# Joining three program blocks into one per engine, with a later store, an earlier weight split and a last head joined out of PSUM

**Trace summary.** How to read it: one execution, slowest core, us unless ns; L and a number is a source line. 1 busy time by engine, 2 the same in 40 slices (tenths; PEclk the granted TensorE clock), 3 DMA queues, 4 the chain that set the end, 5 groups by cost and what they waited for, 6 DMA issues and landing times.

```text
span 2443.1 us, 49672 instructions
## 1 busy us (share of the span) xinstructions
PE 2359.3 (97%) x15265; PEld 1264.5 (52%) x15564; DVE 1796.2 (74%) x3023; ACT 1447.0 (59%) x2480; POOL 1522.3 (62%) x1309
## 2 busy tenths in 40 slices
PE   7999989999999999999999999999999999999995
PEld 3444444444555555555555555555555555555553
DVE  8677653656777777777777777777777777777777
ACT  6345423224666666666666666666666666666663
POOL 3344335575666777766666676677776666666663
PEclk9999999999999999999999999999999999999998
DMA  8001010000332222222222222222222222222233
GB/s 258 23 24 30 26 26 1 26 17 33 82 67 60 59 66 66 69 63 63 68 59 61 65 63 66 59 59 68 66 68 64 64 66 59 61 64 63 66 85 120
DMA packets 347493, 151.18 MB, mean 62 GB/s; under 512 B 296096, under 2 KB 317600, under 8 KB 346944
## 3 DMA queue, kind: packets, MB, share of 16 engines
q1 hardware_dynamic: 345344, 146.52, 24.3%
q10 hardware_dynamic: 2112, 4.19, 0.5%
HBM read 75.13 MB, written 8.40 MB: 34 GB/s over the span
## 4 chain that ended last, share of the span: by engine, by line
PE 73%; DVE 1%; issue 1%; ACT 0%; SPq 0%; DMA 0%; DVEq 0%
PE bank L2015 46%; PE bank L2007 26%; DVE y_sum L1875 0%; DVE y_sum L2000 0%; SPq L1419 0%; ACT y_sum L1003 0%; DMA kT_lo<-region 0%; DVE y_sum L1021 0%; DVE x_sb L1849 0%; DVE x_sb L1024 0%; PE bank L2163 0%; DVE x_sb L1866 0%; DVE bank L1831 0%; ACT region L1601 0%; DVE region L1812 0%
## 5 line engine op out<-in xcount | busy, mean ns | idle before, releaser
L1875 DVE TENSOR_TENSOR y_sum<-bank,y_sum 128x512 f32<-128x512 f32 x496 | 333.5, 683 | 91.5 <-PE bank L2007 91.5
L2007 PE MATMUL bank<-ow_hi,x_sb 128*128 128x512 f16 x1024 | 388.9, 380 | 12.0 <-DVE y_sum L1875 7.4
L2015 PE MATMUL bank<-xnT_hi,w_lo 128*128 128x512 f16 x1024 | 388.1, 379 | 6.6
L1508 POOL TENSOR_TENSOR region<-region 128x512 bf16<-128x512 f32 x128 | 161.7, 1263 | 370.8 <-ACT region L1630 370.8
L2015 PE MATMUL bank<-xnT_hi,w_hi 128*128 128x512 f16 x1024 | 388.1, 379 | 3.5 <-PEq L1032 1.8
L2015 PE MATMUL bank<-xnT_lo,w_hi 128*128 128x512 bf16 x898 | 340.3, 379 | 0.0
L2015 PE MATMUL bank<-xsum_hi,w_lo 128*128 128x512 f16 x768 | 291.9, 380 | 5.0
L2015 PE MATMUL bank<-xsum_hi,w_hi 128*128 128x512 f16 x768 | 292.1, 380 | 0.2 <-ACT region L1601 0.2
L860 POOL TENSOR_TENSOR w_lo<-w_stage,w_hi 128x1792 bf16<-128x1792 f32 x64 | 229.8, 3591 | 78.2 <-ACT w_hi L856 78.1
L2015 PE MATMUL bank<-xsum_lo,w_hi 128*128 128x512 bf16 x673 | 256.1, 380 | 0.0
L1601 ACT ACTIVATE region<-bank 128x512 f32<-128x512 f32 x256 | 152.7, 597 | 162.9 <-PE bank L2015 162.9
(11 more groups left out here) (258 smaller groups left out, 5869.3 us busy)
## 6 DMA issues: line engine op xcount, KB each, us to landing
w_stage<-proj_w_dram SPq DMA_DIRECT2D x128, 256.0 KB, 2.8
ow_stage<-out_w_dram SPq DMA_DIRECT2D x32, 256.5 KB, 2.7
w_stage<-w_dram SPq DMA_DIRECT2D x24, 224.0 KB, 2.6
x_spill<-x_sb SPq DMA_DIRECT2D x4, 1024.0 KB, 4.1
x_sb<-x_dram SPq DMA_DIRECT2D x3, 1024.0 KB, 11.2
region<-gate_q_dram SPq DMA_DIRECT2D x5, 512.0 KB, 10.1
region<-up_q_dram SPq DMA_DIRECT2D x5, 512.0 KB, 9.3
region<-down_q_dram SPq DMA_DIRECT2D x5, 512.0 KB, 4.4
```

Source lines behind the costliest of these rows:

```text
L1508: nc.gpsimd.tensor_tensor(k_lo[:, b, half(n)], k_f[:, half(n)], k_hi[:, b, half(n)], ALU.subtract).then_inc(k_lo_done, 1)
L1875: nc.vector.tensor_tensor(yt, bank[C_BANK[n % 2]][:], yt, ALU.add).then_inc(y_done, 1)
L2007: mm = nc.tensor.matmul(out, w, a, start=start and n == 0, stop=stop and n == len(pairs) - 1)
L2015: mm = nc.tensor.matmul(out[:], w, a, start=n == 0 and not onto, stop=n == len(pairs) - 1, skip_group_check=onto)
```

**Timings so far.**

| what | value |
|---|---|
| time, median of 3 (lowest, highest) | 2444.3 us (2442.31, 2445.22) |
| the profiled execution: time, span | 2444.89 us, 2443.1 us |
| TensorE busy in the span | 2359.3 us (97%) |
| VectorE, ScalarE, GpSimd busy | 1796.2, 1447.0, 1522.3 us |
| chain that ended last | 73% matmuls, 72% on the two lines of the third phase |
| 345 to 350 us: TensorE busy, granted clock | 0.00 of 5 us, 0.50 |
| 350 to 355 us: the same | 4.67 of 5 us, 0.60 |
| 620 to 625 us: the same | 1.39 of 5 us, 0.87 |
| 625 to 630 us: the same | 5.00 of 5 us, 0.50 |
| 360 to 600 us, the second phase, in stretches of 10 us | TensorE busy 9.1 to 10.0 us where looked at |
| 2435 to 2443 us: TensorE busy, DMA busy share, bytes moved | 0.00 us, 0.91, 338 GB/s |

**Task.**

```
x = L0_attn_x                                   # 2 x 1024 tokens of 512
xn = layernorm(x)
x = x + L0_attn(xn) + L0_ffn(xn)                # layer 0: softmax over 16 x 16 scores of a token; low-rank + quantized ffn
xn = layernorm(x)
x = x + L1_attn(xn) + L1_ffn(xn)

# L1_ffn: routing weights are the sum of the two largest of 8 logits
logits = xn @ gate_w;  routing = sum(top_k(logits, 2))
h = relu(xn @ up_w) ** 2;  shared = h @ down_w
out = layernorm(shared + (xn @ fc1_w @ expert_w) * routing @ fc2_w) * gamma + beta

# L1_attn: 32 heads of 128; linear attention with a decayed state, chunk by chunk of the sequence
q, k, v = silu(xn @ qkv_w.T);  o = intra(q, k, v) + inter(q * q_decay, state)
state = state * block_decay + (k * k_decay).T @ v
o = norm_w * o * rsqrt(mean(o * o) + eps)       # over all heads of a token
out = (sigmoid(xn @ gate_w.T) * o) @ out_w.T    # summed over the heads
```

**Patch.** The three blocks become one: each phase now returns its five programs, and one block calls them one after the other on each engine, with waits on single events where the blocks' ends stood. The routing weights are loaded and split in layer 0. In the feed-forward, the last norm's moments, factors and tiles are placed some steps later between the first up-products. The store of the last four rows of the layer's input comes behind the transposes of values and keys of the first odd iteration. At the end, the last head's output products go to eight banks and are joined straight from PSUM with the scaled sum on VectorE; the sum of squares of batch 0 is taken earlier, and ScalarE with GpSimd scale and add three tiles of batch 0 instead of eight. The loops of the phases stay as they were. The diff is cut to this, with changes of indentation left out.

```diff
 (build)
+            with nc.Block() as block:
...
+                @block.tensor
+                def _(pe):
+                    layer0.tensor(pe)
+                    ffn1.tensor(pe)
+                    attn1.tensor(pe)
 (layer 0: SyncE, GpSimd)
+                sp.dma_start(route_f[:], t["route_w"]).then_inc(w_in, 16)
...
             block_of_tokens(0)
+        pool.wait_ge(w_in, 112)
+        nc.gpsimd.tensor_copy(route_hi[:], route_f[:]).then_inc(route_split, 1)
+        pool.wait_ge(route_split, 1)
+        nc.gpsimd.tensor_tensor(route_lo[:], route_f[:], route_hi[:], ALU.subtract).then_inc(route_split, 1)
             with pool.Fori(1, NBLK) as j:
                 block_of_tokens(j)
 (feed-forward of layer 1)
-    TILES_AT = {o: (o - 1,) for o in range(1, 1 + TPB)}
+    TILES_AT = {o: (o - 3,) for o in range(3, 3 + TPB)}
-            sp.dma_start(route_f[:], t["route_w"]).then_inc(in1, 16)
+        sp.wait_ge(lat_mm, 1)
+        sp.wait_ge(*x0_done)
...
-            norm.act_sqrt(act, LAST)
+        act.wait_ge(*x0_done)
...
+                if isinstance(j, int) and o == 1:
+                    norm.act_sqrt(act, LAST)
...
-            norm.dve_moments(dve, LAST)
-            norm.dve_factors(dve, LAST)
...
+                    if o == 1:
+                        dve.wait_ge(*att0_added)
+                        norm.dve_moments(dve, LAST)
+                    if o == 2:
+                        norm.dve_factors(dve, LAST)
...
-                    pe.wait_ge(route_split, 2)
+                pe.wait_ge(*route_split)
...
+            if isinstance(j, int):
+                pe.wait_ge(*x0_done)
                 up_part(range(OT1 // 2))
 (attention: SyncE)
                 turn_values(i - 1, 0, 1)
                 turn_keys(i - 1, 1)
+            if after_start(i):
+                sp.wait_ge(x1_done, NT)
+                spill.store(sp, NBLK - 1)
...
             even(0, 0, after=False)
-            sp.wait_ge(x1_done, NT)
-            spill.store(sp, NBLK - 1)
             odd(1, 0)
...
-            parts = ((0, 0, 4), (1, 0, 2), (1, 2, 2), (1, 4, 2), (0, 4, 4), (1, 6, 2))
+        pairs = [(1, NTB - SCALED0 + n + 2, NTB + n, NTB + n + 2) for n in range(0, NTB, 2)]
+        parts = [(1, NTB - SCALED0, SCALED0, NTB)] + pairs[:-1] + [(0, SCALED0, 0, SCALED0)] + pairs[-1:]
 (attention: GpSimd; SCALED0 = 3, LAST_OUT = 6, 0, 1, 3, 4, 5, 7, 2)
-            for n in range(NTB):
+        pool.wait_ge(rms_step, RMS_STEP0 + 2 * RMS_STEPS + NTB)
+        for n in range(SCALED0):
                 pool.wait_ge(y_scaled, n + 1)
                 nc.gpsimd.tensor_tensor(y[:, n, :], y[:, n, :], x1_tile(0, n), ALU.add).then_inc(out_ready[0], 1)
 (attention: VectorE)
             for n in range(2, 5):
                 add_out(a - 1, 0, n)
+        rms_variance(0)
             states(a, 0)
             add_out(a - 1, 0, 5)
             states_lo(a, 0)
+        rms_factors(0)
...
-            rms_variance(0)
-            add_out(a, 1, 0)
-            rms_factors(0)
-            for n in range(1, 4):
-                add_out(a, 1, n)
+        for i in range(SCALED0, NTB):
+            scaled_and_added(i, x1_tile(0, i)).then_inc(out_ready[1], 1)
             rms_variance(1)
-            add_out(a, 1, 4)
             rms_factors(1)
-            for n in range(5, NOUT):
-                add_out(a, 1, n)
...
             for n in range(NTB):
+            scaled_and_added(NTB + n, x1_tile(1, n)).then_inc(rms_step, 1)
+        for n in range(NTB):
+            dve.wait_ge(rms_step, steps + n + 1)
+            dve.wait_ge(c_done, NOUT * a + n + 1)
                 i = NTB + n
-                nc.vector.scalar_tensor_tensor(y[:, i, :], y[:, i, :], small[:, 5, i:i + 1], x1_tile(1, n),
+            nc.vector.scalar_tensor_tensor(y[:, i, :], bank[LAST_OUT[n]][:], small[:, 5, i:i + 1], y[:, i, :],
                                                ALU.mult, ALU.add).then_inc(out_ready[1], 1)
 (attention: TensorE)
             product_6(0, 0, UA)
+        pe.wait_ge(*ffn1_summed)
             product_1(0, 0, UB, 0)
...
-            for n in range(1, 6):
+        for n in range(1, 4):
+            output(a - 1, n, head)
+        sum_squares(0)
+        for n in range(4, 6):
                 output(a - 1, n, head)
...
-            sum_squares(0)
-            for n in range(3):
-                output(a, n, head)
+            group(bank[LAST_OUT[n]][:], passes(g_hi[:, ts], g_lo[:, ts], hw.ow_hi[:], hw.ow_lo[:])).then_inc(c_done, 1)
+
+        for n in range(4):
+            last_output(n)
             sum_squares(1)
-            for n in range(3, NOUT):
-                output(a, n, head)
+        for n in range(4, NOUT):
+            last_output(n)
```

More of the change, by code:

```diff
@@ L8 @@
 from contextlib import ExitStack
+from dataclasses import dataclass
 import numpy as np
@@ new lines, in scalar, with stack_part, block_of_tokens @@
+    def scalar(act):
+        def stack_part(j, i, b):
+            wait(act, xa_done, 2 * j + (2 if i == 2 else 1))
+            wait(act, (gl_done, ul_done, dl_done)[i], (OT0, OT0, TPB)[i] * j)
+            rows = stack_rows[i][0]
+            nc.scalar.activation(stack[i][rows], bank[b][rows], ACT.Copy, scale=LR).then_inc(stack_hi, 1)
+        norm.act_sqrt(act, 0)
+        norm.act_rows(act, 0, 0)
+        for i in range(TPB):
+            if i + 1 < TPB:
+                norm.act_rows(act, 0, i + 1)
+            norm.act_hi(act, 0, i)
+        act.wait_ge(scale_done, 2)
+        def block_of_tokens(j):
+            stack_part(j, 0, XA)
+            stack_part(j, 1, XA)
+            for o in range(OT0 + 1):
+                n, stats_group, tiles = inserted(j, o)
+                for tile in tiles:
+                    n.act_rows(act, *tile)
+                if o < OT0:
+                    wait(act, gm_done, upto(j, o))
+                    wait(act, s_done, upto(j, o - 2))
+                    nc.scalar.activation(g[:, o % 2, :], bank[o % 2][:], ACT.Copy,
+                                         scale=w0["scale"][:, 0, o:o + 1]).then_inc(gs_done, 1)
+                    wait(act, um_done, upto(j, o))
+                    wait(act, h_done, upto(j, o - 2))
+                    nc.scalar.activation(u[:, o % 2, :], bank[2 + o % 2][:], ACT.Copy,
+                                         scale=w0["scale"][:, 1, o:o + 1]).then_inc(us_done, 1)
+                for tile in tiles:
+                    n.act_hi(act, *tile)
+                if o >= 1:
+                    wait(act, g_done, upto(j, o - 1))
+                    wait(act, h_lo_done, upto(j, o - 3))
+                    nc.scalar.activation(s[:, (o - 1) % 2, :], g[:, (o - 1) % 2, :], ACT.Silu).then_inc(s_done, 1)
+                if stats_group is not None:
+                    n.act_sqrt(act, stats_group)
+            stack_part(j, 2, HA)
+            wait(act, score_done, j + 1)
+            nc.scalar.activation(prob[:], prob[:], ACT.Exp, scale=QD ** -0.5).then_inc(exp_done, 1)
+        block_of_tokens(0)
+        with act.Fori(1, NBLK) as j:
+            block_of_tokens(j)
@@ new lines, in tensor, with split_products, project_qkv, block_of_tokens @@
+    def tensor(pe):
+        def split_products(out, pairs):
+            for n, (w, a) in enumerate(pairs):
+                mm = nc.tensor.matmul(out, w, a, start=(n == 0), stop=(n == len(pairs) - 1))
+            return mm
+        def project_qkv(part):
+            if part == 0:
+                pe.wait_ge(w48_done, 2)
+                pe.wait_ge(norm.lo_done, NT)
+            n = NT // 2
+            for i in range(part * n, (part + 1) * n):
+                tok = slice(i * P, (i + 1) * P)
+                at = (i - part * n) * 3 * QD
+                mm = split_products(bank[QKV_BANK[part]][:, at:at + 3 * QD], [p for k in range(KT) for p in passes(
+                    xnT_hi[:, k, tok], xnT_lo[:, k, tok], w48_hi[:, k, :], w48_lo[:, k, :])])
+            mm.then_inc(qkv_done, 1)
+        pe.wait_ge(id_done, 2)
+        for i in range(TPB):
+            norm.pe_turn(pe, 0, i)
+        pe.wait_ge(norm.lo_done, TPB)
+        def block_of_tokens(j):
+            first = isinstance(j, int)
+            tok = ds(j * BLK, BLK)
+            xh = [xnT_hi[:, k, tok] for k in range(KT)]
+            xl = [xnT_lo[:, k, tok] for k in range(KT)]
+            Ah, Al = w0["A_hi"], w0["A_lo"]
+            if first:
+                pe.wait_ge(chunk_done, A_READY)
+            wait(pe, scaled_done, TPB * j - 1 if not first else 0)
+            split_products(bank[XA][:], [p for k in range(KT) for p in passes(
+                Ah[:, k * P:(k + 1) * P], Al[:, k * P:(k + 1) * P], xh[k], xl[k])]).then_inc(xa_done, 1)
+            for o in range(OT0):
+                rows = slice(o * P, (o + 1) * P)
+                if o == 0:
+                    wait(pe, scaled_done, TPB * j)
+                if o == 1:
+                    wait(pe, xl_done, TPB * j)
+                if first and o % 2 == 0:
+                    pe.wait_ge(chunk_done, GATE_READY[o // 2])
```

(269 more changed lines are left out.)

2235 lines of the change are left out of this document (972 added, 1263 removed).

**After the run.** Change in run time: -0.92%.

The kernel takes 2422.34 us (median of 4, 2422.18 to 2422.42) against 2444.76 us for the kernel before beside it (2442.31 to 2447.58). The ratio is 0.9908, 95% interval 0.9894 to 0.9922: 22.4 us less. The profiled execution took 2422.42 us, its span is 2420.6 us, 22.5 us under the span of before.

The account below looks back on a forecast made before the run. TensorE, 97% busy, was taken to bound the kernel; gains of 10 us (first boundary), 6 us (second) and 4 us (end) sum to 20 us off 2444.3, or 2424 us, range 2416 to 2434 us.

Parts of the forecast that it names:

- TensorE bounds the kernel: Whole kernel: TensorE 97% busy, so gain comes only where it stands or runs at lower clock: two phase boundaries and end.
- the strongest way to a slower kernel: Attention loop: engines enter in another phase, each of 31 passes takes 1 us longer, ending at 2455 us; chance slower 0.03.
- First boundary: Layer 0 to feed-forward: 10 us of 10.5 taken back, from TensorE's 8.55 us stand and 2.0 us of lower clock.
- the clock of 0.60 from 350 to 355 us: Lower clock behind the first boundary's wait, put at 5 x 0.40 = 2.0 us of loss.
- Second boundary: Feed-forward to attention: 6 us, from the block's end (1.8), a shorter wait for turned keys and most of 2.5 us half clock.
- the wait that would remain: Second boundary: the 3.6 us wait for turned keys should shrink to about 1 us.
- End: Behind the last products: VectorE done at about 2434 instead of 2436.9 us, last store about 5 us more; 4 us gain.
- the delay ahead of them: End: some 1.5 us of batch 0's small steps moved ahead of VectorE's last work.

**Why the prediction was right, and where its terms were off.**

The main cause of the 22.4 us is at the end of layer 0, where about 10 us were won. TensorE had finished there at 341.56 us and stood until 350.11 us, since the block ended only when its slowest engine did, and that was GpSimd, whose last four additions ended at 349.75 us. With the block's end put back alone TensorE's wait of 8.55 us came back, and the half clock behind it, which made the feed-forward 1.8 us longer. That kernel took 2433.11 us (beside 2441.25 us for the kernel before) against 2422.34 us for the changed one (beside 2444.76 us). With one wait for those additions in place of the block's end it took 2432.57 us. So it is the wait, and not the making of blocks, that cost.

*TensorE bounds the kernel, and the gain comes from where it stands or runs at the lower clock: two boundaries and the end.* Right. The loop between them takes 56.67 us a pass in both kernels, and the lead over 30 passes goes from 18.91 to 18.92 us. That the engines would settle in another phase and lose 1 us in each pass, the strongest way to a slower kernel, did not come about.

*First boundary: forecast 10 us, since TensorE would no longer stand for GpSimd nor restart at the lower clock.* The lead of the changed kernel grew by 11.54 us. The distance between the two products fell by 8.71 us (9.15 to 0.44), and the feed-forward itself took 2.83 us less (235.47 to 232.64 us). The prediction had 2.0 us of that, the clock of 0.60 from 350 to 355 us. Left out was that the clock can drop where TensorE does not wait. It did so, for some 3 us each time, in two later token blocks before (0.84 from 470 to 480 us, 0.83 from 530 to 540 us), and in only one after (0.83 from 520 to 530 us). That is about 1.7 us which no part of the change aims at, and so luck. It was partly paid back by the norm's first tile, now later in the feed-forward: TensorE is busy for 4.35 of the 5 us from 355 us on. Three more traces have this boundary as changed: one with a single drop has a feed-forward of 232.6 us, two with two drops 234.3 and 234.4 us. Compared at the same number of drops, the change is worth 9.8 us here (two in each) or, with the block's end put back alone, 10.5 us (one in each); the rest is how the drops fell.

The Trainium skill, in TensorE: Matmul & The Clock Gate, section "What's actually happening", says that "the default state is throttled, and activity releases the throttle". The restart in the trace of before agrees: the granted clock is 0.50 from 345 to 350 us, where TensorE stands, the matmuls are 0.43 us apart from 350.11 us on, and 0.22 us apart from 354.17 us on.

*Second boundary: forecast 6 us, for the block's end and for transposes that no longer stand behind the store.* The lead grew by 7.15 us. The block's end was 1.95 us of it, for which the prediction had 1.8 us; put back alone, it made the distance 2.16 us instead of 0.21 us and changed nothing behind it. The store's order was the other 5.20 us: the store of the layer's last input rows waited for sums that end at 616.81 us, and stood in the queue ahead of transposes whose values were ready at 611.04 us. SyncE's queue before:

```profile
616.84 0.33 SPq L955 DMA_DIRECT2D x_spill<-x_sb  x1
617.21 1.98 SPq L1419 DMA_TRANSPOSE x_sb<-v_hi  x1
```

With the store put back alone, TensorE waited 3.6 us for the turned (transposed) keys again, the clock was 0.58 in the 5 us around that wait, and 5.06 us were lost. The term that was mis-sized is the wait that would remain: the prediction left about 1 us of the 3.6 us for the keys, and that wait vanished, and with it all of the half clock. Against it TensorE's other short waits of this stage rose from 2.2 to 2.8 us. How much the half clock costs differs between traces: with both blocks' ends, the store and the old end put back the keys were waited for 3.6 us too, but the clock was 0.73 from 625 to 630 us where it was 0.50 before, and from the attention's first product to the group of 12 small products in the first loop pass it was 58.68 us, not 59.89 us. So the order of the store is worth 4.0 to 5.2 us, and a part of the 1.2 us above the forecast is a long stretch of half clock in the trace of before.

*End: forecast 4 us, for less work of VectorE behind the last products.* It gave 3.6 us, and two errors in it nearly cancel. What VectorE does there was sized well: the five scalings of batch 0 took 3.39 us (3.5 predicted), the small steps of batch 1 1.9 us (2), the eight scalings and eight joins 10.66 us (11), together some 0.6 us less than forecast. Too small was the delay ahead of them, put at 1.5 us for the small steps of batch 0 that moved ahead. Counted from the last such group of small products in the loop (2376.06 us before, 2357.15 us after), VectorE had its last gated values done 39.56 us later in the kernel before and 42.13 us later in the changed one: 2.6 us of delay. Of this 1.4 us is a delay of TensorE's last attention products, whose lead fell from 18.91 to 17.50 us: TensorE's own sums of squares of batch 0, 16 narrow matmuls, now come ahead of them (lead 17.93 us behind these), and it then waits 2.22 us instead of 1.79 us for an addition to `y_sum`. The other 1.2 us is a fall of the granted clock to half among these products (0.90 from 2390 to 2395 us, 0.76 from 2395 to 2400 us), which no part of the change aims at: two other traces with the new end have no such fall, and there the delay is 1.4 us. The kernel before had such a fall too (0.66 from 2415 to 2420 us), so it weighs little in the difference. VectorE ended 2.9 us earlier in its own frame, as predicted, and the last store ended 5.5 us behind it, not 5 us (6.2 us before). Over eight traces, three with the old end and five with the new one, the new end is 3.2 us shorter, and as much without any such fall (65.5 and 65.7 us against 62.3 us).

Part of the old end's length was VectorE against GpSimd. The small steps on 128x8 values took 1.18 to 1.28 us each while GpSimd added tiles, and take 0.17 us each in the new end, where GpSimd waits until VectorE has scaled:

```profile
2422.91 0.17 DVE L160 TENSOR_TENSOR small<-small 128x8 f32<-128x8 f32 x1
2423.10 3.71 POOL L1594 TENSOR_TENSOR y_sum<-y_sum,xnT_hi 128x512 f32<-128x512 f32 x3 [3.28 <-ACT y_sum L1790]
2423.11 1.28 DVE L162 TENSOR_TENSOR small<-small 128x8 f32<-128x8 f32 x1
2424.43 1.19 DVE L164 TENSOR_SCALAR small<-small 128x8 f32<-128x8 f32 x1
```

These are lines of the kernel before: the step ahead of GpSimd's additions takes 0.17 us, the ones beside them 1.2 us, about one GpSimd addition each. The Trainium skill, in SBUF — State Buffer, section "SBUF: two separate sides", calls the port pair that VectorE and GpSimd share an exclusive lock, held for a whole instruction. These rows agree: 1.2 us is what one GpSimd addition takes there (3.71 us for three).

The sum forecast was 20 us and the measured one 22.4 us, of which 1.5 us came in at the first boundary, by the missing drop of the clock, 1.2 us at the second, and the end was 0.4 us the other way. The places and causes of the gain were those forecast; luck has a part in the sizes, by the drops of the clock.

**What to carry to other kernels.**

Where phases follow one another in blocks, look at each boundary for the engine that sets the time and ask which of the others it stands for: here four additions on GpSimd, which the next products did not need, cost 8.5 us and the clock behind it another 2 us. SyncE's queue worked in the order of the program here, so a store that waits for late data is to stand behind transfers whose data are ready, if somebody waits for those: that was worth 4 to 5 us. Put each part back alone, and compare distances between landmarks in the traces: they told 2 us apart where the times of one kernel spread over up to 8.7 us.

**What the runs showed of the hardware that was not expected.**

The granted clock also fell on a TensorE that did not wait. In the second phase it fell just behind the routing products, 48 matmuls with only 8 columns each, in two token blocks of before and in one of after. Stretches of 1 us of the kernel before (start:end length, busy time of TensorE, weight loads, VectorE, ScalarE and GpSimd, granted clock, DMA share, GB/s):

```profile
532.00:533.00 1.00, 1.00 (x29) 0.77 (x26) 0.96 (x3) 0.47 (x1) 1.00 (x2) 1.00 0.00 0
533.00:534.00 1.00, 1.00 (x17) 0.77 (x14) 0.95 (x2) 1.00 (x3) 1.00 (x2) 1.00 0.00 0
534.00:535.00 1.00, 1.00 (x13) 0.76 (x14) 0.00 (x0) 1.00 (x2) 0.92 (x3) 0.96 0.00 0
535.00:536.00 1.00, 0.78 (x2) 0.32 (x3) 0.71 (x5) 0.94 (x2) 1.00 (x1) 0.50 0.00 0
```

TensorE counts as busy all through the narrow products, and the clock is 0.50 when the wide ones come back; each such drop costs about 1.7 us (a feed-forward of 232.6 us with one, of 234.3 and 234.4 us with two). In all eight traces the loop of this phase has one or two such drops behind three groups of narrow products, which take 2.4 us each. The same 48 matmuls ahead of the loop take 1.2 us, and none of the eight traces has a drop behind them. Two kernels whose code is that of the changed one up to the end of the loop had one drop (the changed kernel itself) and two (the old end put back), so the number is not fixed by the code, and it is one source of the spread of times. No run here moved or removed the narrow products: that they cause the drop was not shown, only that it follows them.
